# A fused graph network on one core: weight blocks beside a gather, last-stage masks in PSUM, and a new order in the relation groups

## The diff under test

1. The segment sums of the first layer are written straight into the wide tile `FULL`, so the copy into it goes. The clearing of that tile (`RB`) is put behind the first requests of the first list round.
2. The blocks of weights and the counts of edges, until now before the second list, are put behind its first payload requests. GpSimd issues 162 columns of `XD` before the first list round, 22 between it and the payload round, and 12 after that (before: 148, 38 and 10).
3. In a relation group VectorE's order is now: score sum, product 0, product 1, basis sum 0, score product, basis sum 1, score reduction (before: score sum, product 0, score product, product 1, basis sum 0, score reduction, basis sum 1). `s_xyu` is raised after the score product as before, which now comes third from the end.
4. In the last stage three masks and the scan's output lie in PSUM, and the two squares of a round are made by ScalarE, with a semaphore each way.

```diff
@@ -426,7 +426,7 @@
...
-        XS_AHEAD, XD_EARLY, XD_MID = 160, 148, 186
+        XS_AHEAD, XD_EARLY, XD_MID = 160, 162, 184
...
@@ -1665,8 +1665,8 @@
                     rn.seq(V.tensor_tensor(rows, rows, e, ALU.add))
                     dve.sem_inc(tick, 1)
 
-            sums_of_dst = lambda src3, dst3, flat: segment_sums(src3, dst3, D, dmask, dfirst,
-                                                                enter=lambda first: carry_run(flat, first))
+            sums_of_dst = lambda src3, dst3, flat, w=D: segment_sums(src3, dst3, D, dmask, dfirst,
+                                                                     enter=lambda first: carry_run(flat, first, w))
             spread_of_dst = lambda ends_only=False: spread_back(
                 S3, D, dend, dstf, enter=lambda flags: carry_run(S, flags, last=True), ends_only=ends_only)
             st.seq(V.tensor_scalar(t2[:, :], NS3[:, :, 1], 0.0, None, ALU.is_equal))
@@ -1681,11 +1681,10 @@
             dve.wait_ge(s_xs, 16 * T)
             out_rows(srcf, t1w[:, 0:T], osi)
             st.seq(V.tensor_tensor(Y3, XS3, bc3(c2[:, :], D), ALU.mult))
-            sums_of_dst(Y3, S3, S)
+            sums_of_dst(Y3, FULL[:, :, 0:D], RB[:, 0:T * TW], TW)
             st.do(V.memset(tm[:, :], 1.0))
             st.wait()
             positions(cs, act0, T, dmask, dfirst, tm[:, 0:1])
-            st.do(V.tensor_copy(FULL[:, :, 0:D], S3))
             st.do(V.tensor_copy(FULL[:, :, D], lcnt[:, 0:T]))
             st.do(V.memset(FULL[:, :, D + 1:TW], 0.0))
             st.wait()
@@ -1707,11 +1706,16 @@
             st.wait()
             st.do(V.memset(lnext, float(ZROW)))
             st.do(V.tensor_copy(p0[:, :, 3], lq[:, 0:CW]))
-            dve.wait_ge(s_fullw, 16)
-            st.do(V.memset(zr[:, :, :], 0.0))
-            st.do(V.memset(RB[:, 0:CW * TW], 0.0))
-            st.wait()
-            list_gather(0, cs, 0, lidx2, row_take(0, cs, TW, RB[:, 0:CW * TW], TW, YW, True), 9)
+            st.wait()
+
+            def clear_sums():
+
+                dve.wait_ge(s_fullw, 16)
+                st.do(V.memset(zr[:, :, :], 0.0))
+                st.do(V.memset(RB[:, 0:CW * TW], 0.0))
+                st.wait()
+
+            list_gather(0, cs, 0, lidx2, row_take(0, cs, TW, RB[:, 0:CW * TW], TW, YW, True), 9, clear_sums)
 
             dve.sem_inc(s_actgo, 1)
             ncarry[0] += 1
@@ -1732,49 +1736,53 @@
-            for k in range(2):
-                st.seq(V.tensor_tensor(prod[:, 0:NH * D].rearrange("p (h o) -> p h o", h=NH),
-                                       wcat[:, :].rearrange("p (h o) -> p h o", h=NH),
...
-                st.seq(V.tensor_copy(rel3[:, k + 1, :], relf[:, :]))
-            st.wait()
-            dve.sem_inc(s_wb, 1)
-            ones_t = ones[:, 0:1].to_broadcast([P, T]).unsqueeze(2)
-            segment_sums(ones_t, c3[:, :].unsqueeze(2), 1, dmask, dfirst)
-            spread_back(c3[:, :].unsqueeze(2), 1, dend, dstf)
-            dve.sem_inc(s_sri, 1)
-            cs = make_list(1, t1w, CW, pb[:, 0:1], float(CW - ZROW))
-            list_gather(1, cs, 0, lq, pay_take(1, cs), 1)
+            cs = make_list(1, t1w, CW, pb[:, 0:1], float(CW - ZROW))
+
+            def weights_and_counts():
+
+                for k in range(2):
+                    st.seq(V.tensor_tensor(prod[:, 0:NH * D].rearrange("p (h o) -> p h o", h=NH),
+                                           wcat[:, :].rearrange("p (h o) -> p h o", h=NH),
...
+                for k in range(2):
+                    st.seq(V.tensor_tensor(relf[:, :], relf[:, :], rel3[:, k, :], ALU.subtract))
+                    st.seq(V.tensor_copy(rel3[:, k + 1, :], relf[:, :]))
+                dve.sem_inc(s_wb, 1)
+
+
+                ones_t = ones[:, 0:1].to_broadcast([P, T]).unsqueeze(2)
+                segment_sums(ones_t, c3[:, :].unsqueeze(2), 1, dmask, dfirst)
+                spread_back(c3[:, :].unsqueeze(2), 1, dend, dstf)
+                dve.sem_inc(s_sri, 1)
+
+            list_gather(1, cs, 0, lq, pay_take(1, cs), 1, weights_and_counts)
             list_masks(1)
@@ -2102,21 +2110,18 @@
                     dve.sem_inc(tick, 1)
                     st.do(V.tensor_tensor(pq3, yh, relg[:, :, NB:RW], ALU.add))
                     basis_mult(0)
-                    st.wait(1)
-                    dve.sem_inc(tick, 1)
-                    st.do(V.tensor_tensor(pr3, xh[:, :, 0:D], pq3, ALU.mult))
+                    st.wait(3)
+                    basis_mult(1)
                     st.wait(1)
                     dve.sem_inc(s_msgu, 2)
-                    basis_mult(1)
+                    basis_sum(0)
+                    st.wait(1)
+                    dve.sem_inc(s_msgu, 2)
+                    st.do(V.tensor_tensor(pr3, xh[:, :, 0:D], pq3, ALU.mult))
+                    basis_sum(1)
                     st.wait(1)
                     dve.sem_inc(s_xyu, 1)
-                    basis_sum(0)
                     st.do(V.tensor_reduce(t1[:, bass.ds(g * GT, GT)], pr3, AX.X, ALU.add))
-                    st.wait(2)
-                    dve.sem_inc(s_msgu, 2)
-                    basis_sum(1)
-                    st.wait(1)
-                    dve.sem_inc(tick, 1)
 
             dve.sem_inc(s_xyu, CREDIT)
             dve.sem_inc(s_msgu, GT)
@@ -2199,44 +2205,53 @@
...
-            def deviation(x3):
-
-                st.seq(V.tensor_tensor(sq3, x3, x3, ALU.mult))
+            act0_p, held_p, dmask_p = bank[6][:, 0:T], bank[6][:, 256:256 + T], bank[7][:, 256:256 + T]
+            sums = v3(pairs[2][:, 0:RC * D])
+            st.do(V.tensor_copy(act0_p, act0[:, :]))
+            st.do(V.tensor_copy(held_p, held[:, :]))
+            st.seq(V.tensor_copy(dmask_p, dmask[:, :]))
+            sq0, rt0 = nsquare[0], nroot[0]
+
+            def deviation(i, m):
+
+                dve.sem_inc(s_sqw, 1)
+                dve.wait_ge(s_sqr, i * 2 + (sq0 + m + 1))
                 dve.sem_inc(tick, 1)
                 st.seq(V.tensor_reduce(half, sq3, AX.X, ALU.add))
-                root()
+                dve.sem_inc(s_rtw, 1)
+                dve.wait_ge(s_rtr, i * 2 + (rt0 + m + 1))
+                dve.sem_inc(tick, 1)
                 st.seq(V.reciprocal(inv, half))
 
             def add_listed(i, y):
 
                 xs = chunk(XS, i)
-                st.seq(V.tensor_tensor(y, y, cols2(act0, i).unsqueeze(2).to_broadcast([P, RC, D]), ALU.mult))
+                st.seq(V.tensor_tensor(y, y, cols2(act0_p, i).unsqueeze(2).to_broadcast([P, RC, D]), ALU.mult))
                 st.seq(V.tensor_tensor(xs, xs, y, ALU.add))
 
             def out_dst(i, y):
 
                 part = prods[:, :, :].rearrange("p a b -> p (a b)")[:, 0:RC * D].rearrange("p (t d) -> p t d", d=D)
-                sums, xs, xd = (chunk(t, i) for t in (S, XS, XD))
+                xs, xd = (chunk(t, i) for t in (XS, XD))
                 center(xs)
-                deviation(xs)
+                deviation(i, 0)
...
                 st.seq(V.tensor_tensor(y, xs, bc3(inv, D), ALU.mult))
                 if not (isinstance(i, int) and i == 0):
 
-                    last = S[:, bass.ds(i * (RC * D) - D, D)]
-                    st.seq(V.scalar_tensor_tensor(out=y[:, 0, :], in0=last, scalar=dmask[:, bass.ds(i * RC, 1)], in1=y[:, 0, :],
-                                                  op0=ALU.mult, op1=ALU.add))
+                    st.seq(V.scalar_tensor_tensor(out=y[:, 0, :], in0=sums[:, RC - 1, :], scalar=dmask[:, bass.ds(i * RC, 1)],
+                                                  in1=y[:, 0, :], op0=ALU.mult, op1=ALU.add))
                 for d in range(D):
-                    st.do(V.tensor_tensor_scan(sums[:, :, d], cols2(dmask, i), y[:, :, d], 0.0, ALU.mult, ALU.add))
+                    st.do(V.tensor_tensor_scan(sums[:, :, d], cols2(dmask_p, i), y[:, :, d], 0.0, ALU.mult, ALU.add))
                 st.wait()
                 dve.sem_inc(tick, 1)
                 st.seq(V.scalar_tensor_tensor(out=xd, in0=xd, scalar=2.0, in1=sums, op0=ALU.mult, op1=ALU.add))
 
-                st.seq(V.tensor_tensor(part, xd, cols2(held, i).unsqueeze(2).to_broadcast([P, RC, D]), ALU.mult))
+                st.seq(V.tensor_tensor(part, xd, cols2(held_p, i).unsqueeze(2).to_broadcast([P, RC, D]), ALU.mult))
                 st.seq(V.tensor_reduce(rowsq, part.rearrange("p t d -> p d t"), AX.X, ALU.add))
                 st.seq(V.tensor_tensor(row, row, rowsq, ALU.add))
...
-                st.seq(V.tensor_scalar(tl[:, :], S3[:, T - 1, :], 0.0, None, ALU.add))
+                st.seq(V.tensor_scalar(tl[:, :], sums[:, RC - 1, :], 0.0, None, ALU.add))
                 carries()
...
@@ -2572,7 +2587,15 @@
                 act.wait_ge(s_ei, 3 + i)
                 A.activation(part, part, ACT.Relu).then_inc(s_eo, 1)
             norm_acts(XD, sq_2)
-            take_roots(("norm",), 2 * ROUNDS + 1)
+            half = roots[:, 0:RC]
+            for i in range(ROUNDS):
+                for m, t in enumerate((XS, XD)):
```

(49 more changed lines are left out.)

## The program it belongs to

```python
edge_index = jnp.stack([src, dst])
x = _layernorm(x + _L0_gnn_ref(x, src, dst), axis=-1)        # 10 steps of propagation
x = _layernorm(x + _L1_gnn_ref(x, edge_index, w, fc_w, fc_b, bias), axis=-1)   # 4 attention heads
x = _layernorm(x + _L2_gnn_ref(x, ..., src, dst, edge_type_86), axis=-1)       # relation layer
x = _layernorm(x + _L3_gnn_ref(x, edge_weight, edge_index, 100000), axis=-1)

# inside _L2_gnn_ref: 86 relations over 16 basis matrices, and a score for each edge
xb = jnp.einsum('ei,bio->ebo', x, weight)
msg = jnp.einsum('eb,ebo->eo', c, xb)
x_hat = x @ A1_w.T + A1_b
y_hat = y @ A2_w.T + A2_b + rel_emb[etype]
a = jnp.tanh(jax.nn.relu(jnp.sum(x_hat * y_hat, axis=-1) / scale))
nei = jax.ops.segment_sum(a[:, None] * msg, dst, num_segments=N)

# _L3_gnn_ref
messages = node_feat[src] * edge_attr[:, None]
aggr = jax.ops.segment_sum(messages, dst, num_segments=num_nodes)
return aggr + node_feat
```

## Where the time went without the edit

| | |
|---|---|
| time, median of 3 runs | 2567.63 us (2566.56 to 2570.95) |
| the profiled execution's own time | 2568.24 us |
| its span in the trace | 2566.5 us |
| VectorE (DVE) busy | 1897.8 us, 74% of the span, 3513 instructions |
| GpSimd (POOL) busy | 1702.5 us, 66%, 1727 instructions |
| ScalarE (ACT) busy | 601.7 us, 23% |
| TensorE (PE) busy | 521.3 us, 20% |
| chain that ended last | DVE 36%, issue 23%, POOL 16%, DMA 11% |

### Profiler output for the unedited kernel

How to read it: one execution, slowest core, us unless ns; L and a number is a source line. 1 busy time by engine, 2 the same in 40 slices (tenths; PEclk the granted TensorE clock), 3 DMA queues, 4 the chain that set the end, 5 groups by cost and what they waited for, 6 DMA issues and landing times.

```text
span 2566.5 us, 24471 instructions
## 1 busy us (share of the span) xinstructions
PE 521.3 (20%) x3579; PEld 333.9 (13%) x3579; DVE 1897.8 (74%) x3513; ACT 601.7 (23%) x1410; POOL 1702.5 (66%) x1727
## 2 busy tenths in 40 slices
PE   5771000068100000000000303540045652000000
PEld 2330000057100000000000301430022321000000
DVE  7776888888874565663689967738789999888871
ACT  7992332223000000000000301541244441200000
POOL 6777767777747766664665767767367660665776
PEclk9996555589555555555555656555555555555555
DMA  7002333200012113322223120111100000210000
GB/s 244 13 12 72 96 97 101 75 13 13 12 64 14 34 13 26 31 27 15 83 54 69 25 69 12 7 36 37 54 8 8 9 9 1 70 15 7 10 9 9
DMA packets 100320, 100.95 MB, mean 39 GB/s; under 512 B 58360, under 2 KB 91304, under 8 KB 98480
## 3 DMA queue, kind: packets, MB, share of 16 engines
q0 software_dynamic: 53664, 20.91, 9.3%
q1 hardware_dynamic: 46288, 79.40, 8.6%
q10 hardware_dynamic: 320, 0.20, 0.0%
HBM read 38.06 MB, written 60.81 MB: 39 GB/s over the span
## 4 chain that ended last, share of the span: by engine, by line
DVE 36%; issue 23%; POOL 16%; DMA 11%; DVEq 3%; PE 2%; ACT 1%; POOLq 1%; SPq 0%; ACTq 0%
POOL ring L778 6%; POOL cring L471 3%; DMA cring<-sums_by_list,cidx 2%; POOL out_dram L911 2%; DMA cring<-sums_by_edge,cidx 1%; DVE RB L1230 1%; POOL attention_by_edge L876 1%; POOL attention_by_edge L795 1%; DVE banks L1111 1%; DVE banks L1101 1%; DVE SW L1107 1%; DVE SW L1116 1%; DVE SW L1106 1%; DVE SW L1354 1%; DVE banks L1095 1%
## 5 line engine op out<-in xcount | busy, mean ns | idle before, releaser
L480 POOL DMA_INDIRECT XS<-in_x_dram,xsi x196 | 199.2, 1017 | 70.1 <-issue 62.4
L480 POOL DMA_INDIRECT SW<-node_table,srci x196 | 200.4, 1022 | 66.1 <-issue 66.1
L480 POOL DMA_INDIRECT XD<-in_x_dram,xdi x196 | 196.0, 1000 | 62.5 <-issue 62.5
L911 POOL DMA_INDIRECT out_dram<-ring,ridx x168 | 175.6, 1045 | 74.1 <-issue 50.4
L471 POOL DMA_INDIRECT cring<-sums_by_list,cidx x128 | 123.8, 967 | 86.0 <-issue 76.0
L895 POOL DMA_INDIRECT out_dram<-z4w,oidx x112 | 111.9, 999 | 80.6 <-ACT oidx L2518 47.2
L2595 PE MATMUL banks<-YW 128*128 128x392 f16 x784 | 139.6, 332 | 46.0 <-ACT YW L2337 45.9
L2677 PE MATMUL banks<-tl,dcar 128*128 128x32 f32 (+1 forms) x14 | 4.4, 405 | 699.9 <-DVEq L1343 523.5
L778 POOL DMA_INDIRECT ring<-rgcn_table,aidx x56 | 56.2, 1003 | 102.9 <-DMA aidx<-rows 86.0
L778 POOL DMA_INDIRECT ring<-x_by_edge,aidx x96 | 91.4, 952 | 48.4 <-issue 43.7
L1014 DVE TENSOR_SCALAR YW<-YW,b_d 128x784 f16<-128x784 f16 x196 | 82.8, 423 | 46.9 <-PE banks L2595 45.0
(11 more groups left out here) (624 smaller groups left out, 3310.7 us busy)
## 6 DMA issues: line engine op xcount, KB each, us to landing
SW<-in_x_dram SPq DMA_DIRECT2D x20, 625.0 KB
out_dram<-SW SPq DMA_DIRECT2D x20, 625.0 KB
sums_by_list<-RB SPq DMA_DIRECT2D x2, 1800.0 KB
sums_by_edge<-RB SPq DMA_DIRECT2D x1, 3528.0 KB, 9.8
sums_by_list<-RB SPq DMA_DIRECT2D x2, 1600.0 KB
XS<-in_x_dram,xsi POOLq DMA_INDIRECT x196
list_values_by_edge<-RB SPq DMA_DIRECT2D x1, 3136.0 KB
attention_by_edge<-RB SPq DMA_DIRECT2D x1, 3136.0 KB
```

The lines of the kernel that those rows point to most:

```text
L480: pool.indirect_dma_start(out=dest[:, t * w:(t + 1) * w], out_offset=None, in_=table, in_offset=bass.IndirectOffsetOnAxis(ap=idx[:, t:t + ...
L911: pool.indirect_dma_start(out=out[:, :], out_offset=bass.IndirectOffsetOnAxis(ap=index(j), axis=0), in_=row(j), in_offset=None, bounds_che ...
```

## A guess before measuring

VectorE, GpSimd's issues and landings take turns in the first layer; VectorE paces the relation groups, GpSimd's issues the last stage. Savings of 7 + 10 + 11 + 3 = 31 us give 2536.5 us, between 2523 and 2551.

## On the chip

The kernel now needs 1.2% less time.

The changed kernel takes 2537.5 us (median of 4 runs, 2537.01 to 2539.14) against 2567.6 us before: a ratio of 0.9882, with a 95% interval of 0.9865 to 0.9899. The forecast was 2536.5 us.

What follows compares the result with a forecast made beforehand.

Steps and rivals of the forecast that it cites:

- First list round: First layer: the 3.4 us copy goes, clearing no longer precedes the first gather, which starts about 7 us earlier, limited by GpSimd.
- Payload round: First layer: 21 us of blocks plus some 13 us for the second trip, against 45 before; 10 to 11 us saved.
- Relation groups: VectorE sets their pace; the 11.3 us wait before the second product goes, the busy time stays: 11 us saved.
- the later release: Score banks in the relation groups: holding up ScalarE and TensorE 0.8 us in each of 49 groups, 39 us; slower overall 0.03.
- Last stage: GpSimd's 28 issues a round set the pace, at 1.045 us and a gap each; fewer SBUF operands save 3 us.
- The square on ScalarE: Last stage: the square moved to ScalarE costs VectorE about what it saved.

## Looking back

### Why the prediction was right on the whole, and where a step failed

The main cause of the outcome: 17.2 of the 30.8 us between the traces come from the first layer, where a copy of 3.4 us went and VectorE's and GpSimd's work was put into each other's waits; 10.2 us from the last stage, where each of GpSimd's scatters now takes 0.988 instead of 1.045 us; about 2 from the relation groups. With one part alone the kernel took 0.992 (first layer), 0.9956 (last stage) and 0.9991 (groups) of its time before. The time was forecast within 1 us, which is luck: two errors, 7 us too little for the last stage and 9 too much for the groups, cancelled in it.

- First list round. The forecast said that the first gather, at 762.65 us, would start about 7 us earlier, held by 14 gathers put before it. It started at 755.11 us. Right. The gain of 8.3 us comes from the copy and the clearing, which were not run apart; the 14 gathers hold the start back: with the old numbers of `XD` columns put back alone it was at 751.97 us instead of 754.73 on the same chip, and the round was done 1.2 us sooner, but the payload was taken 4.5 us later.
- Payload round. The forecast said that VectorE's blocks of weights and counts, 21 us, would hide the landings of the first eight gathers and hold up the second eight, the second trip, 10 to 11 us saved. It saved 8.9 us (17.2 - 8.3), and the second trip's first gather was issued at 877.33 us, behind the last count at 874.68. With 7 us of the blocks put elsewhere a kernel with the release put back early (see the groups) got 7.2 us faster (2524.56 to 2517.4), and the second trip's first gather was then issued at 870.21 us, which shows that they were what held it. Right, 1 to 2 us too high.
- Relation groups. The failed step was "VectorE sets their pace. The wait of 11.3 us ... goes; the busy time stays: 11 us". The wait went, but the stage shortened by 1.8 us. The score product was moved behind the second long product and a long sum, so it starts 3.59 us after the score sum instead of 1.33, and the release of its bank, for which ScalarE waits at a round's end, comes 2 us later (ScalarE's copy starts 4.13 us after the score sum instead of 2.16). In the middle of a round that costs nothing: a group takes 5.10 us instead of 5.42. At each end of a round of seven the next group uses the same bank, ScalarE copies from it before it goes on to the new round's work, and VectorE waits 2.56 us for the score terms instead of 0.3. Both rounds take 39.0 us: over the stage 49 x 0.32 = 15.7 us are gained, and 20.0 - 6.3 = 13.7 us of waits for the score terms come on top, which leaves 2.0. With the release put back early and the second product still unheld, the round takes 36.75 us and the kernel 0.9819 of the time before on its chip, where the changed kernel takes 0.9882 on its own. The forecast had named the later release as the strongest way to the other side, but as a price on each of 49 groups; it was paid once a round.
- Last stage. The mechanism was right and its size wrong: the forecast counted 3 us and the runs showed 10 to 11. GpSimd waits once, 21.3 us for the first filled slot, and then goes through 168 scatters with 0.30 us between them (once 1.63), so each of the 57 ns saved in an issue reaches the end: 168 x 0.057 = 9.6 us. The rows ahead of the forecast had the count and the mean, and the timeline would have shown some long issues (up to 1.84 us where the others take 0.98) beside VectorE's instructions with two SBUF operands. With the squares put back on VectorE, and masks and sums left in PSUM, the mean issue rose to 1027 ns and the kernel took 6.1 us more, so the squares carry 39 of the 57 ns and the masks and sums the rest; two added products a round from SBUF alone made the issue beside the first of them 1.7 us long in each of five rounds, the same products with one operand in PSUM left it at 0.98. The square on ScalarE costs VectorE a wait instead of an instruction (16.6 us in all for 14, against 15.3 us of squares, 14 x 1.092), as forecast.

The Trainium skill (SBUF — State Buffer, the section "SBUF: two separate sides") says that VectorE and GpSimd share one pair of ports as an exclusive lock, taken by a VectorE operation with two SBUF inputs only against a GpSimd operation that reads SBUF, and that the other then blocks for the whole instruction. The traces agree with the blocking: an issue beside a square ended 0.85 us after it, nearly its usual length of 0.98. No run here shows whether an issue reads SBUF.

### What to carry to other kernels

Before an instruction is moved back to close a gap, follow the semaphore behind it: what counts is not who waits for it in the middle of a loop, but where a buffer is used twice in a row, here at the seam of an odd-sized round, and what else the waiting engine has behind that wait in its program. Where GpSimd's indirect DMAs set the pace, multiply their count by what each could lose: an operand moved to PSUM on VectorE can be worth more than VectorE's own work. A block of work put into a wait should be no longer than the wait, where the next request stands behind it.

### What was unexpected of the hardware

- One VectorE product of 128x896 with both operands in SBUF stretched a scatter's issue on GpSimd from 0.98 to as much as 1.90 us; with one operand in PSUM it stayed at 0.98 us, with VectorE's own time unchanged (1.09 to 1.11 us). The stretched issue ended 0.85 to 0.86 us after the product, whenever it began. A copy of 128x1376 with its one operand in SBUF (0.88 us) did the same (1.63 us).
- A short instruction between two long ones costs little: the score product, 281 ns by its record, moves the start of the next instruction by 0.20 us when nothing waits for it (its start at 1969.35 us, the next at 1969.55), but a wait for it in the old place left VectorE idle for 11.3 us in 49 groups besides.
- The kernel before took 2577.14 us on one chip and 2567.6 to 2569.39 us on others. On the slower chip a run whose code is the old one up to the relation groups reached them at 1887.6 us instead of 1879.9; 4.2 us of that came in the list rounds between the payload and the first layer's sums (911.1 to 1259.6 us, against 910.2 to 1254.5), and its last stage was no longer than before (2302.6 to 2529.7 us, against 2296.8 to 2523.4: 227.1 and 226.6).
